# A recurrent-attention and feed-forward layer on one core: first turn in another order (level five ahead of the key projection, exponential's table loaded early, one rotated piece between the chunks, z in another bank)

## The chip, the core and the metric

The kernel runs on one core of a Trainium2 chip. A core has TensorE (PE, with its weight loads as PEld), VectorE (DVE), ScalarE (ACT), GpSimd (POOL) and SyncE (SP, which here only issues DMAs). The metric is the device time of one execution in microseconds (us); lower is better.

## The reference

One layer over 1024 tokens of 256 channels, all in float32: a token-shift linear attention with a decaying state, a layer norm, a feed-forward part whose input and middle are rotated by a Hadamard transform, and a second layer norm. Cut to what matters:

```python
xx  = shifted(x) - x
z   = tanh((x + xx * maa_x) @ w1)                 # five mixes of 32 columns
xn  = x + xx * (maa_n + z_n @ w2_n)               # n = w, k, v, r, g
r, k, v, g = xr @ W_r.T, xk @ W_k.T, xv @ W_v.T, silu(xg @ W_g.T)
w   = exp(-exp(tanh(xw @ dw1) @ dw2 + decay))
for t in tokens:                                  # 4 heads of 64
    out_t = r_t @ (u * k_t v_t + S);  S = k_t v_t + w_t * S
y   = layernorm(x + (groupnorm(out) * gamma + beta) * g @ W_o.T)
h   = silu(rot(y * su) @ W_gate.T * s) * (rot(y * su) @ W_up.T * s)
out = layernorm(y + rot(h * sd) @ W_down.T * s)
```

## The kernel before

The 1024 tokens are worked in four groups of 256 (`G`, `TG`), each in two chunks of 128 (`J`, `Q`). Every engine has its program written out by hand, one function for each step, and the steps meet through semaphores: a step begins with its `wait_ge`s, and an engine works its steps strictly in the order in which they are written. So the order of the work is the order of the calls in `first_turn`, `turn` and `late_turn` of each engine. Turn g works group g's recurrence and, from turn 1 on, the feed-forward part of group g-1; it also prepares the mixes, the decay, k and r of a coming group. The change is in the first turn (g = 0), which has no feed-forward work to fill in with.

The recurrence of a chunk is done as seven levels (`LEVELS`, blocks of 1 to 64 tokens). In level n, TensorE multiplies 16 small products of `rq` and `kq` into one of two pairs of PSUM banks (`level`, L1237: even levels into `even_pair`, banks 3 and 4; odd ones into `odd_pair`, banks 1 and 2). DVE then decays the queries (`rq`, L798), POOL the keys (`kq`, L423), and DVE multiplies the decays of neighbours (`wdec`, L803); both must be done before TensorE's next level. The result goes to `A`: levels 0 to 4 by DVE's predicated copies (L814), levels 5 and 6 by ACT's copies (`rectangles`, L594). After level 6 come `k_transpose` (L1253, needs the keys of level 6), whose result ACT copies out (`kT_out`, L600), and then `chunk` for j = 0 and 1: the output matmuls (L1266, L1269), and the state matmuls (L1278) whose result DVE adds to `S` (`state`, L830). `chunk(0, 0)` has its state matmuls wait for `kT_ready` and, in the first turn, for `exp_ready` 2, since bank 0, which they write, holds the decay of group 1 until ACT's exponential (`decay_exp`, L542) has read it:

```python
                if j == 0:
                    pe.wait_ge(kT_ready, g + 1)
                    pe.wait_ge(bonus_copied, g + 1)
                    if first:
                        pe.wait_ge(exp_ready, 2)
```

The other steps of the first turn that the change touches, on TensorE: `dec1` and `dec2` (L1155, L1163: the decay of group 1, by way of ACT's tanh `decay_tanh`, L530), `channels(1, "k")` (L1182: the key projection, needs `x_k` from POOL's `mix_add`, L410), `rotate_down(0)` (L1320: the first of four pieces of the down weights' rotation, which DVE's `scale_down(0)`, L922, scales), `mix_gate(1)` (L1125), `v(1)` (L1200), `z(2)` (L1112, L1114: the input of tanh for group 2, read by ACT's `z`, L524 and L525), `norm_transpose(0)` (L1289), `channels(1, "r")`, `mix_tiled(2)` (L1147). The group norm of turn 0 runs from ACT's `square` (L605) over DVE's sums (L859, L862), POOL's power (`group_rsqrt`, L428) and DVE's `norm` (L867) to `norm_transpose`. `z(2)` and `norm_transpose` both use bank 3, so `norm_transpose(0)` waits until ACT's tanh has read z. POOL also splits the up and gate weights into a high and a low part (`split_low`, L445) in this turn.

Of the kernel before, what the change touches and what calls it, by code (L numbers as in the profile page):

```python
# [25 lines left out]
ACT = mybir.ActivationFunctionType  # L26
# [13 lines left out]
DMIX = 32  # L40
# [31 lines left out]
MIXES = ["w", "k", "r", "v", "g"]  # L72

Z_BANK = 5
Z_BANK_2 = 3
MIX_BANK = {"w": 6, "k": 1, "r": 0, "v": 7, "g": 5}
DEC1_BANK = 6
DEC2_BANK = 0
# [51 lines left out]
def build(nc, d):  # L130
    with ExitStack() as ctx:  # L131
# [44 lines left out]
        ztg = sb("ztg", [DMIX, TG])  # L176
# [35 lines left out]
        sg = sb("sg", [P, 2, TG])  # L212
# [301 lines left out]
        def _(act):  # L514
# [12 lines left out]
            def decay_tanh(g):  # L527
                act.wait_ge(dec1_psum, g + 1)
                wait_last(act, dec2_psum, g)
                nc.scalar.activation(tdec[:], bank[DEC1_BANK][0:DDEC, 0:TG], ACT.Tanh).then_inc(dec1_tanh, 1)  # L530

            def k_out(g):
                act.wait_ge(k_psum, g + 1)
                wait_last(act, kT_psum, g - 1)
                nc.scalar.copy(kq[:, g % 2], halves(proj_bank(g, "k"))).then_inc(k_ready, 1)

            def decay_exp(g):

                act.wait_ge(dec2_psum, g + 1)
                wait_last(act, w_ready, g)  # L540
                for c in range(CH):
                    last = nc.scalar.activation(edec[:, c], half(DEC2_BANK, c), ACT.Exp, bias=vcol("decay", c))  # L542
                last.then_inc(exp_ready, 1)

            def decay(g):

                act.wait_ge(exp_ready, g + 1)
                if g > 1:
                    act.wait_ge(wprod, 7 * g - 13)
                    act.wait_ge(k_scaled, 7 * g - 13)  # L550
                nc.scalar.activation(dec(0, g), edec[:], ACT.Exp, scale=-1.0).then_inc(w_ready, 1)
# [33 lines left out]
            def rectangles(g, n):  # L585

                Ln = LEVELS[n]
                act.wait_ge(level_psum, 2 * (7 * g + n + 1))
                act.wait_ge(A_copied, MASKED * (g + 1))
                src = of_level(n).rearrange("p e (a b l) -> p e a b l", a=J * CH, l=Ln)  # L590
                dst = A[:].rearrange("p e a (b h l) -> p e a b h l", h=2, l=Ln)
                for b in range(Q // (2 * Ln)):
                    lo = 2 * Ln * b
                    last = nc.scalar.copy(dst[lo:lo + Ln, :, :, b, 1], src[lo:lo + Ln, :, :, b])  # L594
                last.then_inc(A_squares, 1)

            def kT_out(g):
                act.wait_ge(kT_psum, g + 1)
                wait_last(act, st_psum, 2 * g)
                nc.scalar.copy(kT[:], bank[kT_bank(g)][:].rearrange("p (j c n) -> p j c n", j=J, c=CH)).then_inc(kT_ready, 1)  # L600
# [56 lines left out]
            def first_turn():  # L657
                act.wait_ge(L["const"], 16)
                bonus_out(0)
                diagonal(0)  # L660
                g_out(0)
                z(1)
                split_high("wup", wu, wup)
                split_high("wgate", wg, wgate)
                decay_tanh(1)
                k_out(1)
                rectangles(0, 5)
                rectangles(0, 6)
                kT_out(0)
                decay_exp(1)  # L670
                decay(1)
                square(0)
                v_out(1)
                z(2)
                affine(0)
                r_out(1)
                decay_tanh(2)
                k_out(2)
                y_signed(1)
                decay_exp(2)  # L680
                decay(2)
# [70 lines left out]
        def _(dve):  # L752
            def token_mix(g):

                dve.wait_ge(xT_loaded[g % 2], 16 * (g // 2) + 16)
                wait_last(dve, mixed_ready, 5 * (g - 1))
                nc.vector.tensor_tensor(xx[:, g % 2], before(g), now(g), ALU.subtract).then_inc(xx_done, 1)
                dve.wait_ge(xx_done, g + 1)
                if g == 0:
                    dve.wait_ge(L["vec"], 16)  # L760
                wait_last(dve, z_psum, g)
                for c in range(CH):
                    last = nc.vector.scalar_tensor_tensor(xxx[:, c], xx[:, g % 2, c], vcol("maa_x", c), now(g)[:, c],
                                                          ALU.mult, ALU.add)
                last.then_inc(xxx_ready, 1)
# [209 lines left out]
            def first_turn():  # L975
                level(0, 0)
                rotate_down(1, 1)
                level(0, 1)
                level(0, 2)
                mix(1, 0)  # L980
                level(0, 3)
                mix(1, 1)
                level(0, 4)
                mix(1, 2)
                level(0, 5)
                mix(1, 3)
                level(0, 6)
                token_mix(2)
                scale_down(0)
                state(0, 0)  # L990
                mix(1, 4)
                group_norm(0)
                state(0, 1)
                group_norm_apply(0)
                gate(0)
                mix(2, 0)
                mix(2, 1)
                r_u_k(1)
                moments1(0, halves(WO_BANK))
                mix(2, 2)  # L1000
                norm1(0, halves(WO_BANK))
                mix(2, 3)
                y_butterfly(1)
                mix(2, 4)
# [88 lines left out]
        def _(pe):  # L1093
# [9 lines left out]
            def z(g):  # L1103
                pe.wait_ge(xxx_ready, g + 1)
                if g == 1:
                    pe.wait_ge(v_ready, 1)
                elif g == 2:
                    pe.wait_ge(A_squares, 2)
                elif g > 2:
                    pe.wait_ge(h_ready, IT * (g - 1))  # L1110
                for c in range(CH):
                    nc.tensor.matmul(half(z_bank(g), 0), w1[:, c, 0:P], xxx[:, c], start=c == 0, stop=c == CH - 1)  # L1112
                for c in range(CH):
                    last = nc.tensor.matmul(bank[z_bank(g)][0:DMIX, TG:2 * TG], w1[:, c, P:P + DMIX], xxx[:, c],  # L1114
                                            start=c == 0, stop=c == CH - 1)
                last.then_inc(z_psum, 1)
# [35 lines left out]
            def dec1(g):  # L1152
                pe.wait_ge(xm_ready, 5 * g + 1)
                for c in range(CH):
                    last = nc.tensor.matmul(bank[DEC1_BANK][0:DDEC, 0:TG], dw1[:, c], xmix("w", g)[:, c], start=c == 0,  # L1155
                                            stop=c == CH - 1)
                last.then_inc(dec1_psum, 1)
# [124 lines left out]

            def norm_transpose(g):
                pe.wait_ge(norm_ready, g + 1)
                if g == 0:
                    pe.wait_ge(z_tanh, 3)
                for c in range(CH):
                    for j in range(J):
                        last = nc.tensor.transpose(bank[NT_BANK][:, c * TG + j * Q:c * TG + (j + 1) * Q],  # L1289
                                                   norm[:, j, c * P:(c + 1) * P], ident)  # L1290
                last.then_inc(nT_psum, 1)
# [100 lines left out]
            def first_turn():  # L1392
                keep_warm(2, constant)
                diagonal(0)
                level(0, 0)
                loaded("W_g")
                channels(0, "g", g_psum)
                level(0, 1)
                z(1)
                level(0, 2)  # L1400
                mix_tiled(1)
                level(0, 3)
                pe.wait_ge(A_copied, 3)
                keep_warm(2, constant)
                level(0, 4)
                dec1(1)
                channels(1, "k", k_psum)
                level(0, 5)
                dec2(1)
                level(0, 6)  # L1410
                rotate_down(0)
                k_transpose(0, True)
                chunk(0, 0, True)
                mix_gate(1)
                chunk(0, 1, True)
                v(1)
                z(2)
                norm_transpose(0)
                channels(1, "r", r_psum)
                mix_tiled(2)  # L1420
                loaded("W_o")
                w_o(0, add_x=True)
                mix_gate(2)
                dec1(2)
                channels(2, "k", k_psum)
                y_transpose(1)
                dec2(2)
# [158 lines left out]
```

## Time and profile before

| | |
|---|---|
| median of 3 runs | 240.07 us (240.05 to 242.67) |
| profiled execution, its own time | 240.22 us |
| its span, first to last instruction | 238.4 us |
| mean granted TensorE clock | 0.981 of full speed |
| busy: PE, DVE, POOL, ACT | 93%, 56%, 41%, 35% of the span |
| DMA: moved, mean rate | 8.92 MB, 37 GB/s |

A profile is of one execution. Times in it count from the first instruction. The time around the span (240.22 - 238.4 = 1.8 us) lies outside the program. In a timeline a row gives the start, the time until the last of its instructions has ended, the engine, the line, the operation, and in brackets the idle time of the engine ahead of it with what ended that.

### The profile page before, as it was taken

How to read it: one execution, taken by the hardware profiler on the slowest of the kernel's cores; microseconds unless marked ns; L12 is line 12 of the kernel's file. 1: busy time of each engine (PE TensorE's matmuls, PEld its weight loads, DVE VectorE, ACT ScalarE, POOL GpSimd, SP SyncE). 2: the span in 40 equal slices, each digit the busy share in tenths (PEclk: the TensorE clock that was granted, in tenths of full speed). 3: DMA queues.
4: the chain of work that ended last, by engine and by line, in shares of the span. 5: the costliest groups of instructions: out<-in, count | busy, mean ns of one | idle time of the engine just before them, and what ended most of it. 6: DMA issues, size and time to landing. Idle time of an engine off the chain costs nothing. (4 is left out here: it accounts for less than half of the span.)

```text
span 238.4 us, 4299 instructions
## 1 busy us (share of the span) xinstructions
PE 222.3 (93%) x1606; PEld 184.5 (77%) x1606; DVE 134.3 (56%) x327; ACT 83.9 (35%) x183; POOL 96.9 (41%) x105
## 2 busy tenths in 40 slices
PE   7999997798999999999999999899989989999992
PEld 5668675586668777996778889898778889868992
DVE  2199996734575466365984773445368634345333
ACT  2125752512239212413268324321252343112520
POOL 1073464876384222146941356231034536002441
PEclk9999999958999999999999999999999999999998
DMA  6993000000010000000011000000003000000101
GB/s 179 395 417 110 0 0 4 0 0 0 4 58 31 3 0 0 4 0 3 0 44 44 0 3 3 0 4 1 0 0 78 13 3 0 0 3 1 44 3 44
DMA packets 4932, 8.92 MB, mean 37 GB/s; under 512 B 592, under 2 KB 3248, under 8 KB 4528
## 3 DMA queue, kind: packets, MB, share of 16 engines
q1 hardware_dynamic: 4496, 8.39, 10.0%
q10 hardware_dynamic: 416, 0.25, 0.4%
q8 instruction: 13, 0.21, 0.4%
q14 instruction: 7, 0.06, 0.1%
HBM read 7.60 MB, written 1.05 MB: 36 GB/s over the span
## 5 line engine op out<-in xcount | busy, mean ns | idle before, releaser
L423 POOL TENSOR_TENSOR kq<-kq,wdec 128x256 f32<-128x256 f32 x28 | 25.7, 918 | 51.9 <-PE even_pair L1237 24.2
L633 ACT ACTIVATE sg<-bank,wsu 128x256 f32<-128x256 f32 x32 | 15.2, 474 | 48.7 <-PE bank L1358 48.7
L451 POOL TENSOR_TENSOR h_lo<-h,h_hi 128x256 fp32r<-128x256 f32 x24 | 17.5, 730 | 15.9 <-ACT h_hi L648 15.7
L798 DVE TENSOR_TENSOR rq<-rq,wdec 128x256 f32<-128x256 f32 x28 | 13.1, 466 | 18.3 <-PE even_pair L1237 10.0
L948 DVE SCALAR_TENSOR_TENSOR h<-bank,wsu,sg 128x256 f32<-128x256 f32 x24 | 11.6, 482 | 17.6 <-ACT sg L633 17.5
L1358 PE MATMUL bank<-xh_hi,wu_lo 128*128 128x256 f32 x64 | 19.9, 312 | 0.2 <-DVE xh_lo L940 0.2
L1237 PEld LDWEIGHTS even_pair<-rq,kq 64*128 64x128 f32 x256 | 15.6, 187 | 4.9 <-DVE rq L798 2.1
L772 DVE SCALAR_TENSOR_TENSOR mixed<-bank,vec,xx 128x256 f32<-128x256 f32 x32 | 13.8, 474 | 9.4 <-PE bank L1147 5.9
L1358 PE MATMUL bank<-xh_hi,wg_lo 128*128 128x256 f32 x64 | 18.9, 295 | 0.0
L1237 PE MATMUL even_pair<-rq,kq 64*128 64x64 f32 x256 | 17.7, 277 | 1.1 <-issue 0.7
L1358 PE MATMUL bank<-xh_lo,wg_hi 128*128 128x256 f32 x64 | 18.1, 283 | 0.0
L1358 PE MATMUL bank<-xh_hi,wu_hi 128*128 128x256 f32 x64 | 18.1, 282 | 0.0
L1358 PE MATMUL bank<-xh_lo,wu_hi 128*128 128x256 f32 x64 | 18.0, 282 | 0.0
L1358 PE MATMUL bank<-xh_hi,wg_hi 128*128 128x256 f32 x64 | 18.0, 282 | 0.0
L1237 PEld LDWEIGHTS odd_pair<-rq,kq 64*128 64x128 f32 x192 | 11.8, 187 | 5.0 <-issue 3.2
L1237 PE MATMUL odd_pair<-rq,kq 64*128 64x64 f32 x192 | 13.3, 277 | 1.9 <-POOL kq L423 1.1
L1358 PEld LDWEIGHTS bank<-xh_hi,wu_lo 128*128 128x128 f32 x64 | 12.1, 190 | 1.6 <-DVE xh_lo L940 0.6
L814 DVE COPY_PREDICATED A<-const,even_pair 128x256 f32<-128x256 uint32 x24 | 11.3, 537 | 3.3 <-ACT A L582 3.3
L1358 PEld LDWEIGHTS bank<-xh_hi,wg_lo 128*128 128x128 f32 x64 | 12.2, 191 | 0.4
L438 POOL TENSOR_TENSOR rs<-m_var,neghalf 128x2 f32<-128x2 f32 x5 | 3.6, 720 | 21.3 <-DVE m_var L841 21.2
L1358 PEld LDWEIGHTS bank<-xh_lo,wg_hi 128*128 128x128 f32 x64 | 12.2, 191 | 0.0
L1358 PEld LDWEIGHTS bank<-xh_hi,wg_hi 128*128 128x128 f32 x64 | 12.2, 191 | 0.0
(174 smaller groups left out, 555.5 us busy)
## 6 DMA issues: line engine op xcount, KB each, us to landing
wdownT<-wdown_dram SPq DMA_DIRECT2D x1, 1024.0 KB, 7.0
wup<-wup_dram SPq DMA_DIRECT2D x1, 1024.0 KB, 9.4
wgate<-wgate_dram SPq DMA_DIRECT2D x1, 1024.0 KB, 11.4
xtok<-xtok_dram SPq DMA_DIRECT2D x4, 256.0 KB, 3.5
xT<-xT_dram SPq DMA_DIRECT2D x3, 257.0 KB, 3.8
out_dram<-outs SPq DMA_DIRECT2D x3, 256.0 KB, 2.2
const<-const_dram SPq DMA_DIRECT2D x1, 417.0 KB, 7.7
xT<-xT_dram SPq DMA_DIRECT2D x1, 256.0 KB, 3.7
```

The source lines that it names most:

```text
L423: nc.gpsimd.tensor_tensor(kk, kk, ww, ALU.mult).then_inc(k_scaled, 1)
L438: nc.gpsimd.tensor_tensor(rs2[:], m2["var"][:], neghalf[:, 0:J], ALU.pow).then_inc(rs2_ready, 1)
L451: nc.gpsimd.tensor_tensor(hs[1][:, it], h[:, it % HB], hs[0][:, it].bitcast(F32), ALU.subtract).then_inc(hl_ready, 1)
L633: nc.scalar.activation(sg[:, it % 2], half(UG_BANK[it % 2], 1), ACT.Silu, scale=wsu[:, IT + it:IT + it + 1]).then_inc(silu_ready, 1)
L772: last = nc.vector.scalar_tensor_tensor(mixed[:, i % 2, c], half(mix_bank(g, MIXES[i]), c), vcol("maa_" + MIXES[i], c), xx[:, g % 2, c], A ...
L798: nc.vector.tensor_tensor(qq, qq, ww, ALU.mult).then_inc(q_scaled, 1)
L814: last = nc.vector.copy_predicated(A[:, e].rearrange("p a (b h l) -> p a b h l", h=2, l=Ln)[:, :, :, 1], masks[:, m0:m0 + HALF].bitcast(U3 ...
L948: nc.vector.scalar_tensor_tensor(to, half(UG_BANK[it % 2], 0), wsu[:, it:it + 1], sg[:, it % 2], ALU.mult, ALU.mult).then_inc(h_ready, 1)
L1237: last = nc.tensor.matmul(of_level(n)[:, e, a * HALF:(a + 1) * HALF].rearrange("p (b l) -> p b l", l=Ln), kq[lo:hi, g % 2, c, j * Q:(j + 1 ...
L1358: last = nc.tensor.matmul(half(b, e), (wu, wg)[e][wp][:, c, it * P:(it + 1) * P], xh[xp][:, c], start=n % 6 == 0, stop=n % 6 == 5)
```

## The change

Five edits, all in the first turn:

- TensorE takes level 5 ahead of `channels(1, "k")`, and level 6 ahead of `dec2(1)`; `rotate_down(0)` goes from ahead of `k_transpose(0)` to between the two chunks, behind the first chunk's state matmuls.
- ACT gets a step `exp_table` right behind `decay_tanh(1)`: an exponential of 32 x 2 elements of `ztg` into a tile that is free, which has the table of exponential loaded there; `decay_exp(1)` goes ahead of `kT_out(0)`, and `rectangles(0, 5)` ahead of `k_out(1)`.
- DVE takes `state(0, 0)` ahead of `scale_down(0)`.
- `z(2)` goes to bank 7 (`Z_BANK_2`). It waits for the gate mix of group 1 to have been read there, `mixed_ready` 10, in place of ACT's copies of `A`.
- `norm_transpose(0)` no longer waits for ACT's tanh of z.

```diff
-Z_BANK_2 = 3
+Z_BANK_2 = 7
...
+            def exp_table():
+
+                act.wait_ge(z_tanh, 2)
+                nc.scalar.activation(sg[0:DMIX, 0, 0:2], ztg[0:DMIX, 0:2], ACT.Exp)
+
...
                 decay_tanh(1)
+                exp_table()
+                rectangles(0, 5)
                 k_out(1)
-                rectangles(0, 5)
                 rectangles(0, 6)
+                decay_exp(1)
                 kT_out(0)
-                decay_exp(1)
                 decay(1)
...
                 token_mix(2)
+                state(0, 0)
                 scale_down(0)
-                state(0, 0)
                 mix(1, 4)
...
                 elif g == 2:
-                    pe.wait_ge(A_squares, 2)
+                    pe.wait_ge(mixed_ready, 5 + 5)
...
                 pe.wait_ge(norm_ready, g + 1)
-                if g == 0:
-                    pe.wait_ge(z_tanh, 3)
...
                 dec1(1)
+                level(0, 5)
                 channels(1, "k", k_psum)
-                level(0, 5)
+                level(0, 6)
                 dec2(1)
-                level(0, 6)
-                rotate_down(0)
                 k_transpose(0, True)
                 chunk(0, 0, True)
+                rotate_down(0)
                 mix_gate(1)
```

TensorE's program before, from `dec1(1)` (the rows with `x_w,dw`) to `mix_gate(1)` (`ztg,w2g`); the rows `rq,kq` are levels 5 and 6:

```order
L1155 MATMUL bank<-x_w,dw 64x256 x2
L1182 MATMUL bank<-x_k,W_k 128x256 x4
L1237 MATMUL odd_pair<-rq,kq 128x64 x8
L1163 MATMUL bank<-tdec,dw 128x256 x2
L1237 MATMUL even_pair<-rq,kq 128x64 x8
L1320 MATMUL bank<-wdownT,const 128x512 x2
L1253 MATMUL bank<-const,kq 128x128 x4
L1266 MATMUL odd_pair<-S,rq 128x128
L1269 MATMUL odd_pair<-vs,A 128x64 x2
L1266 MATMUL odd_pair<-S,rq 128x128
L1269 MATMUL odd_pair<-vs,A 128x64 x2
L1278 MATMUL bank<-vs,kT 128x128 x2
```

The same place of TensorE's program now (its lines stand 6 higher, for `rotate_down` 4):

```order
L1161 MATMUL bank<-x_w,dw 64x256 x2
L1243 MATMUL odd_pair<-rq,kq 128x64 x8
L1188 MATMUL bank<-x_k,W_k 128x256 x4
L1243 MATMUL even_pair<-rq,kq 128x64 x8
L1169 MATMUL bank<-tdec,dw 128x256 x2
L1259 MATMUL bank<-const,kq 128x128 x4
L1272 MATMUL odd_pair<-S,rq 128x128
L1275 MATMUL odd_pair<-vs,A 128x64 x2
L1272 MATMUL odd_pair<-S,rq 128x128
L1275 MATMUL odd_pair<-vs,A 128x64 x2
L1284 MATMUL bank<-vs,kT 128x128 x2
L1324 MATMUL bank<-wdownT,const 128x512 x2
```

Level 5 stands ahead of the key projection, level 6 ahead of `dec2`, and the rotation (`wdownT,const`) behind the first chunk's state matmuls (`vs,kT`).

ACT's program before, from the tanh of the decay (`tdec`) to the decay of group 1 (`wdec`):

```order
L530 ACTIVATE tdec<-bank 64x256
L535 COPY kq<-bank 128x512
L594 COPY A<-odd_pair 32x8x32 x2
L594 COPY A<-even_pair 64x8x64
L600 COPY kT<-bank 128x512
L542 ACT_TABLE_LOAD
L542 ACTIVATE edec<-bank,vec 128x256 x2
L551 ACTIVATE wdec<-edec 128x512
```

The same place of ACT's program now:

```order
L530 ACTIVATE tdec<-bank 64x256
L548 ACT_TABLE_LOAD
L548 ACTIVATE sg<-ztg 32x2
L599 COPY A<-odd_pair 32x8x32 x2
L535 COPY kq<-bank 128x512
L599 COPY A<-even_pair 64x8x64
L542 ACTIVATE edec<-bank,vec 128x256 x2
L605 COPY kT<-bank 128x512
L556 ACTIVATE wdec<-edec 128x512
```

The table load moved from behind the copy of `kT` to behind the tanh; there is one load here in both, and none is added at the tanh of z that follows. The exponential (`edec`) now stands ahead of the copy of `kT`.

## Rows read from the trace of the kernel before

**Rows 1.** The profile's page: busy time of each engine, and granted clock by slice.

```profile
PE 222.3 (93%) x1606; PEld 184.5 (77%) x1606; DVE 134.3 (56%) x327; ACT 83.9 (35%) x183; POOL 96.9 (41%) x105
...
PEclk9999999958999999999999999999999999999998
```

**Rows 2.** Windows: stretch, length, busy time of each engine (instructions), granted clock, DMA.

```profile
46.20:47.80 1.60, 0.00 (x0) 0.02 (x1) 0.50 (x2) 1.56 (x4) 1.60 (x2) 1.00 0.00 0
...
48.40:55.20 6.80, 6.80 (x24) 5.75 (x24) 3.23 (x10) 0.60 (x1) 4.10 (x5) 0.50 0.00 0
...
75.00:100.00 25.00, 25.00 (x210) 20.34 (x209) 13.18 (x36) 7.39 (x16) 5.88 (x7) 1.00 0.01 1
```

**Rows 3.** Timeline of TensorE's matmuls, 37 to 60 us: start, duration, then the work.

```profile
37.32 1.99 PE L1182 MATMUL bank<-x_k,W_k 128*128 128x256 f32 x8 [1.22 <-POOL x_k L410]
39.25 1.11 PE L1237 MATMUL odd_pair<-rq,kq 64*128 64x64 f32 x16
40.19 1.08 PE L1163 MATMUL bank<-tdec,dw 64*128 64x256 f32 x4
41.43 1.11 PE L1237 MATMUL even_pair<-rq,kq 64*128 64x64 f32 x16 [0.16 <-issue]
42.47 1.98 PE L1320 MATMUL bank<-wdownT,const 128*128 128x512 f32 x4
44.29 0.60 PE L1253 MATMUL bank<-const,kq 128*128 128x128 f32 x4
...
47.81 0.68 PE L1278 MATMUL bank<-vs,kT 128*128 128x128 f32 x4 [1.63 <-ACT edec L542]
48.42 2.07 PE L1125 MATMUL bank<-ztg,w2g 32*128 32x256 f32 x4
...
56.36 1.03 PE L1112 MATMUL even_pair<-xxx,w 128*128 128x256 f32 x4
...
59.18 0.63 PE L1289 MATMUL even_pair<-const,norm 128*128 128x128 f32 x4 [0.82 <-ACT ztg L525]
59.65 1.89 PE L1182 MATMUL even_pair<-x_r,W_r 128*128 128x256 f32 x8
```

**Rows 4.** Timeline of ACT, 36 to 54 us.

```profile
36.14 0.38 ACT L530 ACTIVATE tdec<-bank 64x256 f32<-64x256 f32 x1 [2.98 <-PE bank L1155]
...
44.93 0.59 ACT L600 COPY kT<-bank 128x512 f32<-128x512 f32 x1 [1.77 <-PE bank L1253]
45.53 1.28 ACT L542 ACT_TABLE_LOAD   x1
46.83 0.84 ACT L542 ACTIVATE edec<-bank,vec 128x256 f32<-128x256 f32 x2
...
53.28 0.60 ACT L605 ACTIVATE sq<-odd_pair 128x512 f32<-128x512 f32 x1 [4.95 <-PE odd_pair L1269]
```

**Rows 5.** Timeline of DVE, 31 to 38 us.

```profile
31.61 0.22 DVE L803 TENSOR_TENSOR wdec<-wdec 128x64 f32<-128x64 f32 x1
...
33.82 1.20 DVE L803 TENSOR_TENSOR wdec<-wdec 128x32 f32<-128x32 f32 x1
...
35.73 0.41 DVE L798 TENSOR_TENSOR rq<-rq,wdec 128x256 f32<-128x256 f32 x1
...
37.22 0.86 DVE L772 SCALAR_TENSOR_TENSOR mixed<-bank,vec,xx 128x256 f32<-128x256 f32 x2
```

**Rows 6.** Timeline of POOL, 33 to 57 us.

```profile
33.70 1.27 POOL L410 TENSOR_TENSOR x_w<-mixed,xT 128x512 f32<-128x512 f32 x1
...
41.29 1.27 POOL L410 TENSOR_TENSOR x_r<-mixed,xT 128x512 f32<-128x512 f32 x1
42.63 0.85 POOL L423 TENSOR_TENSOR kq<-kq,wdec 128x256 f32<-128x256 f32 x1
...
45.99 4.93 POOL L445 TENSOR_TENSOR wu_lo<-wup,wu_hi 128x512 fp32r<-128x512 f32 x4 [0.76 <-DVE xxx L763]
...
54.88 1.65 POOL L428 TENSOR_TENSOR grs<-gvar,neghalf 128x8 f32<-128x8 f32 x1 [2.13 <-DVE gvar L862]
```

## Prediction

> **What bounds the kernel now.** I read the page first, then windows around the one place where it shows a lowered clock, then the timelines of TensorE and of the engines that it waits for. On the page TensorE is busy 93% of the span and no other engine over 56% [rows 1]: what shortens the time must shorten TensorE's own path. The clock row shows one dip in the middle, the slices at 48 to 60 us. The windows say what happened: from 46.2 to 47.8 TensorE does nothing, at the upper clock level (2.4 GHz), and from 48.4 to 55.2 it is busy without a pause at 0.50, the lower level (1.2 GHz) [rows 2]. From 75 to 100 us it is busy 25.00 of 25 us [rows 2]. So 36 to 60 us, the end of the first turn, has TensorE's waits and its slow stretch, and behind it work is dense: a start that comes earlier is handed on.
>
> In TensorE's timeline four idle times end there [rows 3]: 1.22 us before the key projection (37.32, released by `x_k`), 0.16 before level 6 (41.43), 1.63 before the state matmuls (47.81, released by ACT's exponential), 0.82 before the norm transposes (59.18, released by ACT's tanh of z). The reader is to see in ACT's timeline why the third is long [rows 4]: `kT` is copied until 45.52, then the table load takes 1.28, then the exponential 0.84, and only at 47.67 may bank 0 be written.
>
> **The change part by part.** I lay the same steps behind each other from the end of `dec1` (37.32 - 1.22 = 36.10) to the start of the r projection (59.65). Length of a step is the time from its start to that of the next one, where nothing waits [rows 3]: key projection 39.25 - 37.32 = 1.93, level 5 40.19 - 39.25 = 0.94, level 6 42.47 - 41.43 = 1.04, rotation 44.29 - 42.47 = 1.82; transposes 59.65 - 59.18 = 0.47; state matmuls 48.42 - 47.81 = 0.61. Transposes and the first chunk's outputs end where the wait of 1.63 begins, 46.18, so together 46.18 - 44.29 = 1.89.
>
> *Level 5 ahead of the key projection.* Its queries are done at 35.73 + 0.41 = 36.14 [rows 5], with `dec1`'s end. It takes 1.11 and falls into the wait of 1.22 for `x_k`. The key projection starts at 37.35 in place of 37.32, and 0.94 leaves its old place. Bounds of what it costs: 0 to 0.15.
>
> *Level 6 ahead of `dec2`.* Its wait of 0.16 goes, if DVE and POOL are done with level 5 while the key projection runs, until 39.28. POOL can start at 37.45 and needs 0.85 [rows 6]: 38.30. DVE has a mix first, until 38.08 [rows 5], then the queries, 0.41: 38.5. If it must wait for POOL, 38.7. Cover 0.6.
>
> *Rotation away from ahead of the transposes.* In its place stands `dec2`, for some 1.04. Level 6 begins at 39.28 and ends at 40.4; POOL's keys of level 6 take 0.85, so 41.3 to 41.4. `dec2` ends about 41.36. The rotation used to hide this wait; I put 0.10 for it, bounds 0 to 0.8 (below). Transposes: 41.46.
>
> *Table load and exponential.* On ACT the load starts behind the tanh, 36.52 [rows 4], and is over at 37.80. The next thing that anyone wants from ACT, the copy of level 5, comes at 37.4 and is due before the first chunk, at 41.9: it costs nothing. The exponential starts behind `dec2`, at 41.45, and ends at 42.3; then `kT` 0.59, done at 42.9. The first chunk's outputs end at 41.46 + 1.89 = 43.35. The wait of 1.63 goes whole, with 0.4 to spare; `kT` is what is late next.
>
> *Clock.* With that pause gone I take the clock to stay at the upper level. Before, from the gate mix to z(2) took 56.36 - 48.42 = 7.94 [rows 3]. At the upper level the gate mix has the form of `dec2`, 1.08; the second chunk is 1.89 - 0.47 + 0.61 = 2.03; v has the form of the key projection, 1.93: 5.04. That is 2.90 saved.
>
> *State ahead of scale_down, rotation between the chunks.* DVE's `state` can start at 44.0, when the state matmuls end, and 1.82 of rotation and 1.08 of gate mix cover it until 46.9 (bounds 0 to nothing: even at its start plus 1.8 it would be covered). `scale_down` comes at 46, and v, which waits for it, at 48.9.
>
> *z in bank 7, no wait for its tanh.* z(2) comes at 50.8. The gate mix of group 1, which must have been read, ends at 46.9, and DVE needs 0.86 behind `scale_down`: 47.8. The new wait costs nothing. The 0.82 before the transposes goes if the norm is there. Second outputs end at 46.86 + 1.42 = 48.3. Before, from ACT's square to the end of POOL's power took 54.88 + 1.65 - 53.28 = 3.25 [rows 4, 6]; `norm`, 512 columns as the square's 0.60, some 0.7 (estimate): 48.4 + 3.25 + 0.7 = 52.35. z ends at 50.82 + 2.00 = 52.8 (59.18 - 0.82 - 56.36 = 2.00). POOL must be free at 50.0 for that: its keys end at 41.4; from there to `wu_lo` it took 45.99 - 43.48 = 2.51 before, `wu_lo` 4.93, then `x_g`, as `x_r`, 1.27: 50.1 [rows 6]. Cover 0.3 to 0.4, so this is the tightest place. No DMA is moved past anything, and SP's queue is untouched.
>
> **Sum:** 0.94 - 0.03 + 0.16 + 0.04 (`dec2`'s 1.08 with no wait behind it counted 1.04) - 0.10 + 1.63 + 2.90 + 0.82 = 6.36. The r projection starts at 53.3 in place of 59.65. The profiled execution took 240.22 (its span 238.4 and 1.8 around it): 240.22 - 6.36 = **233.9 us**. The median shown, 240.07, is 0.15 below that execution, within the error of the sum. Own range of this case 232.9 to 234.9: some 0.3 for steps whose distance is not seen before, 0.7 for later work that shifts with it.
>
> **Rivals.**
>
> *POOL paces the stretch.* A short product on DVE took 1.20 at 33.82, against 0.22 at 31.61, and ended at 35.02, just after POOL's `x_w` (33.70 + 1.27 = 34.97) [rows 5, 6]: it stood behind POOL. The two orders are 38.3 DVE's queries, then POOL's `x_r` (my sum), or `x_r` first, until 39.6; then the queries end at 40.0, level 6 starts 0.8 late, and POOL's later keys with it: 234.7. With the same again at `wu_lo` and the power: 235.5. The Trainium skill, page "SBUF — State Buffer", section "SBUF: two separate sides", makes this a rule: a DVE operation with two SBUF inputs and one of GpSimd hold the shared ports exclusively, and whichever starts first has them for the whole instruction. The wdec rows agree; who comes first at 38.3 they don't tell. For this rival: POOL gets more packed. Against: at 38.3 DVE's queries have been waiting since 38.1, before POOL's keys end.
>
> *The clock falls anyway.* If shorter waits suffice, the 2.90 are not gained: 236.8. Against: the wait of 1.22 before 37.32 was followed by the upper level until 48.4, and the new waits sum to some 0.1. For: the trace has just one fall, so which waits matter is known from one case. The Trainium skill, "TensorE: Matmul & The Clock Gate", section "A second HAM failure mode: psum-queue depth-cycling", says that frequent micro-idles between groups of matmuls can have the clock go to and fro; no row here shows it.
>
> *Slower than before: the clock falls in the new first turn and stays low until the dense stretch.* Work that took 5.04 at the upper level took 7.94 at the lower, a factor 1.575. Low from 36 us to where the dense stretch then begins (75 - 6.4 = 68.6) is 32.6 us of work, 18.7 lost: 240.2 - 6.4 + 18.7 = 252.5. It decides from 6.36 / 0.575 = 11 us of work at the lower level on, and makes over 2% from (6.36 + 4.8) / 0.575 = 19.4 on. Against: before, dense work brought the clock back within 6.8 us [rows 2], and nothing in the new order waits more.
>
> That the change does not do what it says is excluded for the load by the order: one load, earlier, and none at the tanh behind it.
>
> **Chances.** Forecast 0.72; POOL paces 0.12; clock falls once 0.12; slower 0.04. A change of 2% (4.8 us, to 235.3) is about what a measurement of this kernel can tell from no change. The forecast and two thirds of the POOL case (0.08) lie beyond it: 0.80 faster. The clock case and the rest of POOL's: 0.16 same. 0.04 slower. The range, 232.9 to 236.8, holds the forecast's own, POOL's prices and reaches to the clock case.
>
> **What would show it.** Right: granted clock 1.00 from 36 to 60 us; level 5 directly behind `dec1`; state matmuls behind the outputs with no wait, near 43.4; table load at 36.5; norm transposes near 52.8 with under 0.2 idle; r projection near 53.3, and all later steps 6 us earlier. Wrong: a 0.50 anywhere before 60; a wait over 0.3 before the transposes of k (POOL's keys) or of the norm (POOL's power); z(2) waiting for the gate mix; or the r projection at 53.3 and yet an end less than 5 us earlier, which would mean that later work does not follow TensorE.

## The result, and the profile after

The changed kernel takes 233.55 us (median of 4 runs, 233.26 to 233.73) beside 240.06 for the kernel before (4 runs, 238.74 to 242.67): ratio 0.9746, 95% interval 0.9702 to 0.979. The profiled execution took 233.60, its span is 231.8, 6.6 less than before. The forecast was 233.9. Ratios, here and below, leave out executions more than 1.5% above the fastest of their kernel, while medians and ranges are of all executions.

The page, busy time and clock of the changed kernel, to set beside [rows 1]:

```profile
PE 218.1 (94%) x1606; PEld 181.1 (78%) x1606; DVE 135.4 (58%) x327; ACT 83.8 (36%) x184; POOL 96.8 (42%) x105
...
PEclk9999999999999999999999999999999999999998
```

The dip in the middle is gone. The windows of the changed kernel (stretch, length, busy time of each engine with its instructions, granted clock, DMA) say the same; the first has the times of the pause in [rows 2], the second the whole stretch of the change, the third the dense stretch:

```profile
46.20:47.80 1.60, 1.60 (x13) 1.27 (x13) 1.26 (x3) 0.00 (x0) 1.60 (x3) 1.00 0.00 0
...
36.00:60.00 24.00, 23.38 (x148) 17.05 (x148) 17.75 (x42) 8.95 (x18) 18.32 (x15) 1.00 0.01 2
...
68.00:93.00 25.00, 25.00 (x209) 20.29 (x208) 13.20 (x37) 7.81 (x17) 6.31 (x7) 1.00 0.01 1
```

The timeline of TensorE's matmuls (start, duration, work, idle time ahead), to set beside [rows 3]; levels 5 and 6 are the rows `rq,kq`:

```profile
36.22 1.11 PE L1243 MATMUL odd_pair<-rq,kq 64*128 64x64 f32 x16
37.35 1.99 PE L1188 MATMUL bank<-x_k,W_k 128*128 128x256 f32 x8
39.28 1.11 PE L1243 MATMUL even_pair<-rq,kq 64*128 64x64 f32 x16
40.22 1.08 PE L1169 MATMUL bank<-tdec,dw 64*128 64x256 f32 x4
41.41 0.66 PE L1259 MATMUL bank<-const,kq 128*128 128x128 f32 x4
...
43.19 0.66 PE L1284 MATMUL bank<-vs,kT 128*128 128x128 f32 x4
43.69 1.88 PE L1324 MATMUL bank<-wdownT,const 128*128 128x512 f32 x4
45.50 1.13 PE L1131 MATMUL bank<-ztg,w2g 32*128 32x256 f32 x4
...
48.44 1.89 PE L1206 MATMUL bank<-W_v,x_v 128*128 128x256 f32 x8
50.17 1.03 PE L1118 MATMUL bank<-xxx,w 128*128 128x256 f32 x4
...
52.58 0.66 PE L1293 MATMUL even_pair<-const,norm 128*128 128x128 f32 x4 [0.40 <-DVE norm L873]
53.07 1.89 PE L1188 MATMUL even_pair<-x_r,W_r 128*128 128x256 f32 x8
```

Of the four waits of [rows 3] three are gone; the last, before the norm transposes, went from 0.82 to 0.40 and has another releaser. The r projection starts at 53.07 in place of 59.65, 6.58 earlier, and the span is shorter by the same 6.6: all that was gained between 36 and 60 us reached the end.

ACT's timeline, to set beside [rows 4]: the load at 36.56 falls into time in which ACT was idle before, the exponential comes directly behind `dec2`, and `kT` is out at 42.69, before the first chunk's outputs end at 43.35.

```profile
36.56 1.28 ACT L548 ACT_TABLE_LOAD   x1
...
41.33 0.84 ACT L542 ACTIVATE edec<-bank,vec 128x256 f32<-128x256 f32 x2 [0.30 <-PE bank L1169]
42.10 0.59 ACT L605 COPY kT<-bank 128x512 f32<-128x512 f32 x1
...
48.14 0.60 ACT L610 ACTIVATE sq<-odd_pair 128x512 f32<-128x512 f32 x1 [4.93 <-PE odd_pair L1275]
```

DVE's timeline, to set beside [rows 5], and behind it POOL's, to set beside [rows 6]. They show where the 0.40 comes from. POOL's power (`grs`) stands behind `x_g` in POOL's program, and `x_g` ends at 48.75 + 1.29 = 50.04. DVE's `gvar` (L868), which the power also waits for, takes 0.57 and ends at 50.06.

```profile
38.04 0.41 DVE L804 TENSOR_TENSOR rq<-rq,wdec 128x256 f32<-128x256 f32 x1
38.38 1.23 DVE L809 TENSOR_TENSOR wdec<-wdec 128x8 f32<-128x8 f32 x1
...
49.49 0.57 DVE L868 TENSOR_SCALAR gvar<-gsum 128x8 f32<-128x8 f32 x1
```

```profile
37.46 0.62 POOL L423 TENSOR_TENSOR kq<-kq,wdec 128x256 f32<-128x256 f32 x1 [0.17 <-PE odd_pair L1243]
38.20 1.38 POOL L410 TENSOR_TENSOR x_r<-mixed,xT 128x512 f32<-128x512 f32 x1
...
48.75 1.29 POOL L410 TENSOR_TENSOR x_g<-mixed,xT 128x512 f32<-128x512 f32 x1
50.15 1.65 POOL L428 TENSOR_TENSOR grs<-gvar,neghalf 128x8 f32<-128x8 f32 x1
```

### The profile page after: what moved, and what is told of

It is laid out like the page before. It is cut to its first block and busy times, and to the rows that moved or that the text cites. A ratio compares the mean times of both kernels' runs of the same rounds, so it can differ in the third digit from the quotient of the medians.

```text
span 231.8 us, 4299 instructions
## 1 busy us (share of the span) xinstructions
PE 218.1 (94%) x1606; PEld 181.1 (78%) x1606; DVE 135.4 (58%) x327; ACT 83.8 (36%) x184; POOL 96.8 (42%) x105
## 3 DMA queue, kind: packets, MB, share of 16 engines
q1 hardware_dynamic: 4496, 8.39, 10.2%
HBM read 7.60 MB, written 1.05 MB: 37 GB/s over the span
```

## The experiments

The kernel before scatters far more than the changed one: over the 63 runs made beside all experiments and the result it took 236.68 to 242.67. Its mean granted clock, on record for 59 of them, scatters too: the five runs from 236.68 to 236.98 have 1.0, most of those near 240.2 have 0.981 to 0.983, as the profiled one. So medians of kernels with a fall are medians over executions with different falls. Beside those five, in which the clock stayed up, the changed kernel gains 3.3 us; beside an execution like the profiled one it gains 6.7.

I therefore also take one length from each profile: from the start of `dec1(1)` to the start of the r projection ("stretch"). Its first rows in the kernel before and in the changed one:

```profile
35.02 1.08 PE L1155 MATMUL bank<-x_w,dw 128*64 128x256 f32 x4
...
35.05 1.08 PE L1161 MATMUL bank<-x_w,dw 128*64 128x256 f32 x4
```

The stretch leaves out when the first turn gets there and what happens behind. The first of these scatters by itself: in three of the profiles (state behind scale_down, power first, load late and rotation back) `dec1(1)` starts at 36.5 to 36.7, in all others at 34.4 to 35.3, and the first two products of z take 2.04 to 2.05 and 1.92 us in those three, at most 1.67 and 1.05 in the others. So two runs with the same mean clock can lie 1 to 2 us apart.

| kernel | median us (range, runs) | ratio to before [95%] | stretch us | fall of the clock in the profile, us at 0.50 |
|---|---|---|---|---|
| before | see below | | 24.63 | 6.8 |
| changed | 233.55 (233.26 to 233.73, 4) | 0.9746 [0.9702, 0.979] | 18.02 | none |
| table load early, alone | 236.22 (235.48 to 237.45, 4) | 0.9877 [0.9791, 0.9964] | 21.88 | 3.4 |
| pause filled | 236.99 (236.67 to 238.96, 10) | 0.9916 [0.9873, 0.9959] | 21.57 | none |
| changed, table load late | 235.66 (234.80 to 236.96, 4) | 0.9867 [0.9764, 0.997] | 19.43 | none |
| levels alone | 238.58 (237.19 to 240.45, 10) | 0.9965 [0.9915, 1.0015] | 23.36 | 6.8 |
| z's bank alone | 240.15 (237.88 to 241.05, 10) | 1.0031 [0.9983, 1.008] | 23.71 | 6.8 |
| changed, rotation back | 233.54 (232.98 to 233.60, 4) | 0.9768 [0.9701, 0.9834] | 18.02 | none |
| changed, state behind scale_down | 234.80 (233.79 to 235.80, 4) | 0.9826 [0.9749, 0.9902] | 18.77 | none |
| changed, power first | 233.04 (232.85 to 236.30, 6) | 0.9787 [0.9711, 0.9863] | 17.62 | 3.4, at 68 us |
| changed, load late and rotation back | 237.24 (234.58 to 241.40, 12) | 0.9914 [0.9868, 0.9959] | 24.11 | 10.2 |
| rotation between the chunks, alone | 239.49 (237.45 to 244.41, 12) | 0.9995 [0.9946, 1.0045] | 22.37 | none |
| changed, again | 233.53 (233.21 to 235.14, 6) | 0.9792 [0.9736, 0.9848] | 18.02 | none |
| changed, power first, again | 232.82 (232.67 to 232.93, 6) | 0.975 [0.9694, 0.9807] | 17.62 | none |

The kernel before took 240.24 in the median beside the first four experiments, 240.12 beside the next four, 239.82 beside the last four.

My theory (A) was that the waits add up and that the pause of 1.63 lowers the clock behind it. The rival (B) was that the fall has another cause.

**The table load early, alone.** Kernel before with the step `exp_table` of the change and its call:

```diff
                 decay_tanh(1)
+                exp_table()
                 k_out(1)
```

> The kernel before, with the early load of exponential's table alone (the step exp_table behind the tanh of the decay); every other order is as before. Theory A (the pause before the state matmuls lowers the clock): the exponential stands behind the copy of kT but without a load, so the wait before the state matmuls shrinks from 1.63 to about 0.35, the granted clock stays 1.00 until 60 us, and the time is 240.07 - 1.3 - 2.9 = 235.9. Theory B (the fall of the clock has another cause): the wait shrinks the same, the clock falls all the same, 238.8.

Measured 236.22, near A's number, but not by A's way. In this kernel's timeline the wait before the state matmuls is 0.22, and its windows show the clock falling all the same, for half as long:

```profile
45.82 0.68 PE L1284 MATMUL bank<-vs,kT 128*128 128x128 f32 x4 [0.22 <-ACT edec L542]
```

```profile
48.00:51.50 3.50, 3.50 (x19) 3.32 (x19) 1.53 (x4) 0.60 (x1) 3.50 (x3) 0.58 0.00 0
```

Two of its four runs have a mean clock of 1.0 (235.48 and 237.45), one 0.999 (235.56); only the profiled one, 0.988, fell. So the clock can fall without the long pause, and A in its strict form does not hold.

**The pause filled.** Kernel before with three products into a free bank, which nobody reads:

```diff
                     if first:
+                        keep_warm(3, constant)
                         pe.wait_ge(exp_ready, 2)
```

> The kernel before, with three products of 128x256 that nobody reads put into TensorE's wait before the state matmuls (some 1.5 us of work in a wait of 1.63). Nothing on the path gets shorter. Theory A: the clock stays at the upper level and 2.9 is saved: 237.2. Theory B: 240.1, with a 0.50 stretch in the windows from 48 to 55 us.

Measured 236.99, as A has it. The products stand in TensorE's timeline where the pause was, and the window that had 0.50 in [rows 2] has 1.00:

```profile
45.69 1.51 PE L1100 MATMUL even_pair<-W_k 128*128 128x256 f32 x6
47.40 0.71 PE L1279 MATMUL bank<-vs,kT 128*128 128x128 f32 x4 [0.19 <-ACT edec L542]
```

```profile
48.40:55.20 6.80, 6.39 (x36) 4.67 (x34) 4.41 (x13) 1.36 (x3) 6.08 (x5) 1.00 0.00 0
```

The stretch is 24.63 - 21.57 = 3.06 shorter, although the state matmuls start only 0.09 earlier in it (12.70 behind the start of `dec1` in place of 12.79). In none of ten runs is the mean clock under 0.995, and eight of them take 236.67 to 237.18, about what the five runs of the kernel before take that kept the clock (236.68 to 236.98). That prices the fall by itself, at about 3 us. It also shows that TensorE's idleness in this pause brings the fall about in the kernel before, where 54 of 59 runs are under 0.995. B does not hold. The wait of 1.22 before the key projection is still there in this kernel.

**The changed kernel with ACT's old order.**

```diff
                 decay_tanh(1)
-                exp_table()
-                rectangles(0, 5)
                 k_out(1)
+                rectangles(0, 5)
                 rectangles(0, 6)
-                decay_exp(1)
                 kT_out(0)
+                decay_exp(1)
                 decay(1)
```

> The changed kernel with ACT's order of before: no exp_table, the table load behind the copy of kT again. TensorE's order, z's bank and DVE's order stay as changed. Both theories: the state matmuls wait some 1.7 again. Theory A: the clock falls again behind that wait, together 233.55 + 1.7 + 2.6 to 2.9 = 237.9 to 238.2. Theory B: the clock stays as it is in the changed kernel, 235.3.

The pause is back, but in the profiled execution the clock stays up, and 235.66 is far from A's 238:

```profile
44.76 0.68 PE L1283 MATMUL bank<-vs,kT 128*128 128x128 f32 x4 [1.63 <-ACT edec L542]
```

```profile
44.70:54.20 9.50, 9.44 (x48) 6.56 (x49) 5.54 (x15) 2.15 (x5) 8.00 (x8) 1.00 0.00 0
```

The stretch is 1.41 longer: 1.63 of pause, less the 0.40 of the wait for the norm, which is gone here, and some 0.2 more elsewhere. So the early load is worth 1.4 in waits, and the pause did not bring a fall in this execution. One of the three other runs, 236.40, has a mean clock of 0.989, so in that one the clock fell somewhere.

**The order of the levels, alone.** Kernel before with:

```diff
+                level(0, 5)
                 channels(1, "k", k_psum)
-                level(0, 5)
+                level(0, 6)
                 dec2(1)
-                level(0, 6)
                 rotate_down(0)
```

> The kernel before, with level 5 ahead of the key projection and level 6 ahead of dec2 alone; the rotation stays ahead of the transposes. All later steps of the first turn come 1.05 earlier (0.94 of level 5, 0.16 of the wait before level 6), the pause of 1.6 before the state matmuls and the fall of the clock stay. Both theories: 239.0. If the order of the levels also spared the fall: 236.1.

Measured 238.58; the stretch is 1.27 shorter with the same fall of 6.8 us, the pause is 1.63 as before. As expected, with 0.2 more. Over whole runs the interval of the ratio, 0.9915 to 1.0015, still includes no change.

```profile
46.70:53.60 6.90, 6.90 (x24) 5.77 (x25) 3.62 (x11) 0.60 (x1) 3.51 (x4) 0.51 0.00 0
```

**z's bank, alone.** Kernel before with:

```diff
-Z_BANK_2 = 3
+Z_BANK_2 = 7
...
-                    pe.wait_ge(A_squares, 2)
+                    pe.wait_ge(mixed_ready, 5 + 5)
...
-                if g == 0:
-                    pe.wait_ge(z_tanh, 3)
```

> The kernel before, with z of group 2 in bank 7 and the norm transposes without their wait for the tanh of z; all else as before. Theory A (the waits add up one by one): the wait of 0.82 before the norm transposes goes, since the norm was done at 57.3 and z ends at 58.4: 0.8 less than before in the same clock, 239.4 beside 240.2. Rival (the norm or the gate mix is as late as the tanh): no change.

The wait of 0.82 is gone from the timeline and the stretch is 0.92 shorter, as A has it. The median is not lower: four of the ten runs have a mean clock of 0.974, lower than any run of the kernel before beside it (0.976 and up), and take 240.6 to 241.1. The three runs at 0.982 to 0.983 take 238.96 to 239.13, beside 239.97 to 240.17 for six of the eleven runs of the kernel before at 0.981 to 0.983 (the other five are longer). So the edit does what was said where the falls are alike; in the median no gain is shown.

**The changed kernel with the rotation ahead of the transposes again.**

```diff
                 dec2(1)
+                rotate_down(0)
                 k_transpose(0, True)
                 chunk(0, 0, True)
-                rotate_down(0)
                 mix_gate(1)
```

> The changed kernel with the rotation ahead of the transposes of k again. Theory A (the move of the rotation only trades one small wait for another): the wait for POOL's keys, 0.1, goes, a wait of about 0.2 for the state comes before the second chunk, as in the run with the early table alone: 233.6, between 233.5 and 233.9. Rival (the move is a main part of the gain): 235 or more, with a wait of over 1 us between the first and the second chunk.

233.54, and a stretch of 18.02, the same to 0.01. TensorE's timeline shows the trade: 0.20 for the state, 0.12 less for the norm, the rest for POOL's keys.

```profile
46.01 0.49 PE L1272 MATMUL odd_pair<-S,rq 128*128 128x128 f32 x2 [0.20 <-DVE S L836]
...
51.91 0.66 PE L1293 MATMUL even_pair<-const,norm 128*128 128x128 f32 x4 [0.28 <-DVE norm L873]
```

In this order the move of the rotation is worth nothing.

**The changed kernel with scale_down ahead of state on DVE again.**

```diff
-                state(0, 0)
                 scale_down(0)
+                state(0, 0)
```

> The changed kernel with scale_down ahead of state on DVE, as before. The state then stands behind the scaling, which waits for the rotation. Theory A: the second chunk waits for the state until about 47.75, 1.2 more; the wait for the norm, 0.40, goes in that time: 234.35. If the new wait also lowers the clock, up to 237. Rival (the order on DVE is of no account): 233.6.

A wait of 1.08 appears, the wait for the norm goes, and the stretch grows by 0.75 (A: 0.8). The four runs are 233.79, 234.03, 235.56 and 235.80. The last is the profiled one, whose `dec1` starts late (36.51), so the median of 234.80 is no measure of what the order on DVE costs.

```profile
49.16 0.49 PE L1272 MATMUL odd_pair<-S,rq 128*128 128x128 f32 x2 [1.08 <-DVE S L836]
```

So DVE's order belongs to the rotation's new place: without it the move would cost.

**POOL's power ahead of x_g.** Changed kernel with:

```diff
-                mix_add(1, 4)
                 group_rsqrt(0)
+                mix_add(1, 4)
```

> The changed kernel with POOL's power of the group norm ahead of x_g (the add of the gate mix of group 1). In the changed kernel DVE's gvar takes 0.57 in place of 0.17, until x_g is over, and the power starts behind both. Theory A (POOL is what the norm transposes wait for, 0.40): power at 49.7 in place of 50.15, the wait of 0.40 goes, 233.15. Rival (x_g, 1.7 later, is waited for in the next turn, or the gain is lost behind): 233.55 or more.

> The changed kernel with POOL's power of the group norm ahead of x_g, once more beside the changed kernel on the same chip. Theory A: 0.4 less than the changed kernel, 233.1. Rival (the fall of the clock at 68 us in one execution of the first run belongs to this order): a median above the changed kernel's, and falls in a sixth or more of the executions.

The changed kernel ran beside the second of them:

> The changed kernel once more, on the same chip as the others and over more executions. Theory A: no pause over 0.4 between 36 and 60 us, so the clock does not fall there: 233.5, and a spread of under 1 where the kernel before has 5. Rival (its first four executions were luck): some executions 1.5 to 3 above.

The first time 233.04, with one run of 236.30 whose trace shows a late `dec1` (36.47) and a fall of 3.4 us at 68 us; the second time 232.82 beside 233.53 for the changed kernel, and no fall. The ranges of the second time, 232.67 to 232.93 and 233.21 to 235.14, do not overlap. In the second profile DVE's `gvar` takes 0.17 again, the power follows at once, and the norm transposes wait for nothing (DVE, POOL, TensorE):

```profile
49.22 0.17 DVE L868 TENSOR_SCALAR gvar<-gsum 128x8 f32<-128x8 f32 x1
```

```profile
49.47 1.65 POOL L428 TENSOR_TENSOR grs<-gvar,neghalf 128x8 f32<-128x8 f32 x1 [0.94 <-DVE gvar L868]
```

```profile
51.91 0.66 PE L1293 MATMUL even_pair<-const,norm 128*128 128x128 f32 x4
```

The stretch is 17.62, the 0.40 exactly. Of the 0.71 between the medians 0.40 is this wait; the remaining 0.3 I cannot place: in the two profiles the first turn also began 0.49 apart (`dec1` at 34.78 and 35.27), which the edit does not touch. The second time this version beats both kernels. The rival of the second run, falls in a sixth or more of the executions, did not show: none of the six is under 0.997. Of the changed kernel's own six runs one, 235.14 at a mean clock of 0.988, lies 1.6 above the others' median, so its spread was not under 1 as A had it; where the clock fell in that run no trace shows.

**What decides the fall?** Two theories: (C) what follows the pause; (D) the pause together with the wait of 1.2 ahead of it. For C and D two kernels: the changed one with ACT's old order and the rotation ahead of the transposes, and the kernel before with nothing but the rotation between the chunks and DVE's state first (both edits are pieces of diffs above).

> The changed kernel with ACT's order of before (table load behind the copy of kT) and with the rotation ahead of the transposes again: the run with the late table once more, but with the gate mix, and no rotation, right behind the pause of 1.6. Theory C (what follows the pause decides: the rotation right behind it keeps the clock up): the clock falls for 6.8 us behind the pause as in the kernel before, 234.9 + 2.9 = 237.8. Theory D (the pause lowers the clock only together with the wait of 1.2 for the key projection's operand ahead of it, which is gone here too): as in the run with the late table, 234.9 to 235.7.

> The kernel before with the rotation between the chunks and DVE's state ahead of scale_down, nothing else: the wait of 1.2 for the key projection and the pause before the state matmuls stay, and the rotation now follows the pause. POOL's keys of level 6 lose their cover, so the transposes wait about 1 us; the pause stays 1.6. Theory C: the clock stays up, 240.1 - 2.9 + 0.7 = 237.9. Theory D: the clock falls as before, 240.8.

The first: 237.24; two of twelve runs keep a clock of 1.0 (234.58, 234.61), the other ten have 0.99 or less, and the profiled one fell for 10.2 us:

```profile
48.20:58.50 10.30, 10.25 (x33) 8.50 (x34) 5.47 (x15) 1.17 (x2) 6.20 (x5) 0.50 0.00 0
```

The second: 239.49; three of twelve runs keep 1.0 (237.45 to 238.01), five have 0.980 to 0.988, four have 0.961 to 0.962 and take 244. The profiled one kept it, with four waits of 0.8 to 1.6:

```profile
43.08 0.66 PE L1253 MATMUL bank<-const,kq 128*128 128x128 f32 x4 [1.00 <-POOL kq L423]
...
46.66 0.68 PE L1278 MATMUL bank<-vs,kT 128*128 128x128 f32 x4 [1.64 <-ACT edec L542]
```

```profile
46.60:57.00 10.40, 9.53 (x49) 6.67 (x50) 5.53 (x15) 2.40 (x5) 8.92 (x8) 1.00 0.00 0
```

In the order of before the move of the rotation costs time: a stretch of 22.37 without a fall, beside 21.57 with the pause filled.

The first speaks against D (no wait of 1.2, and yet falls), the second against C (rotation behind the pause, and yet falls in most runs). As strict rules neither stands. What the runs show is how often the mean clock of a whole run is under 0.995. With the pause of 1.6 left idle: kernel before 54 of 59, z's bank alone 10 of 10, levels alone 9 of 10, load late and rotation back 10 of 12, rotation alone 9 of 12, load late 1 of 4. With the pause gone or filled: pause filled none of 10, changed kernel 1 of 10, rotation back none of 4, power first 1 of 12, table load early 1 of 4, state behind 1 of 4. So the pause makes a fall likely, but it is not needed for one and does not always bring one. The fall at 68 us in the first run with the power first is the plainest case: from 34 us on TensorE's longest wait ahead of it was 0.47, and the same wait stands in the changed kernel's trace with no fall behind it. What makes one execution keep the clock and the next lose it stays open.

## Why the prediction was right, point by point

- **Level 5 in the wait for x_k, level 6 ahead of dec2.** As worked out: the key projection at 37.35, level 6 at 39.28, both to the hundredth. DVE's queries (38.04) came ahead of POOL's `x_r` (38.20), although POOL's keys took 0.62 and not 0.85 and were done at 38.08; so the POOL rival's first step did not happen. Its lock did, one instruction later and harmlessly: `wdec` took 1.23.
- **Rotation moved, 0.10 for POOL's keys.** Transposes at 41.41 (41.46). The move itself is worth nothing in the new order, by the run with the rotation back.
- **Table load.** State matmuls at 43.19 with no wait; I had the outputs' end at 43.35. The load is worth 1.41 in waits, since a part of the 1.63 would have been covered by the wait for the norm.
- **Clock.** Priced at 2.90. From the gate mix to z(2) it is 50.17 - 45.50 = 4.67 at the upper level, not 5.04, so the term is 7.94 - 4.67 = 3.27. I had taken v from a row of the key projection (1.93) and the second chunk from rows with waits at their edges; v is 1.73. The filled pause gives 3.06 by itself, 0.09 of it ahead of the state matmuls and with a new wait of 0.20 for the state behind them. The reason was right in its direction only: the pause matters, but it neither always lowers the clock nor is alone in that. The term also belongs to the execution that was profiled; in the five runs of the kernel before that kept the clock there was nothing of it to gain. The factor of 1.575 for work at the lower level was too small as well: with 4.67 it is 1.70, and the last 1.2 of the 7.94 lie behind the window at 0.50 [rows 2]. It stood only in the price of the rival of a lasting fall, which did not happen.
- **Norm transposes.** This step failed. I had their wait of 0.82 go whole, with a cover of 0.3 to 0.4; 0.40 was left. The chain from the square to the power's end was taken as 3.25 from a stretch in which POOL had nothing else; in the new order `x_g` runs there, `gvar` stands behind it, and the chain is 50.15 + 1.65 - 48.14 = 3.66. POOL's own order would have held the power until 50.04 without the long `gvar`, which ended at 50.06; the two are not separated. And z ended at 52.18, 0.62 earlier than forecast, so it covered less, while the norm was 0.2 later (51.83 + 0.69 = 52.52, not 52.35). The prediction named it as the tightest place and a wait over 0.3 as a sign of error. It is the POOL rival's mechanism at a smaller price; the power ahead of `x_g` shows the cause, `x_g` standing in front, by removing it.
- **Sum.** 6.36 forecast, 6.58 measured at the r projection: the clock 0.37 more, the norm 0.40 less, and 0.25 from steps that follow each other more closely than their old distances (state matmuls 0.50, not 0.61; transposes to the end of the outputs 1.78, not 1.89). That the errors of the two large terms cancelled was luck.
- **Later work follows.** 6.58 at 53 us, 6.6 at the end.

By the parts, each from its own run: levels 1.27, z's bank 0.92, load 1.41, clock 3.06, rotation with state 0. That is 6.66 against 24.63 - 18.02 = 6.61. The first two and the clock were measured in the kernel before, the load in the changed one, where the wait for the norm takes back a part of it; so the sum holds for this order of adding them.

## What to carry to other kernels

Work that is ready belongs into the wait for something that is not, and a table load into idle time of its engine: both cost nothing here, and each gave over 1 us. A pause of TensorE can cost twice, once itself and once in the clock behind it; products that nobody reads showed by themselves what the second part costs, about 3 us here. When a chain moves to another time, look at who else uses its engines there: a duration from a quiet stretch is too short for a busy one.

## What the runs showed of the hardware that was not expected

- The same program keeps or loses the upper clock level (2.4 GHz) from execution to execution: the kernel before took 236.68 to 242.67 over 63 runs, at mean clocks from 1.0 down to 0.976 in the 59 that have one on record. One profile shows one of these cases.
- A pause of 1.63 was not enough for a fall in one execution (changed kernel, late load), while in another a fall came behind waits of 1.2, 0.16, 0.22 and 0.20 (early load alone), and in a third with no wait over 0.47 from 34 us on (power first, fall at 68 us).
- A DVE operation of 128x8 elements, 0.17 by itself, took 0.57 beside a POOL add of 128x512 that had started 0.74 earlier, and ended with it. The Trainium skill, page "SBUF — State Buffer", section "SBUF: two separate sides", has GpSimd and some DVE operations hold a shared pair of ports for a whole instruction; its rule agrees with `gvar` ending 0.02 after `x_g`.
